# Where the first tile table is made in a sorted two-expert kernel: its steps move from group 6's router into group 7's, and ScalarE's last four pieces of work change order

## The edit

Three things change; no instruction is added or taken away but six fillers. On ACT `rough_rstd` of group 7 goes ahead of the ranks of group 6, and its exponentials ahead of the table copy:

```diff
+            rough_rstd(NG - 1)
             copy_rank(NG - 2)
+            exp_router(NG - 1)
             copy_table(0)
-            rough_rstd(NG - 1)
-            exp_router(NG - 1)
             nc.scalar.preload_act_table(ACT.Gelu)
             copy_rank(NG - 1)
```

On DVE the early steps leave `last_norms_and_second`, where bn_stats and norms of group 7 close up (cut; the rest of the function goes on in this way):

```diff
                 first_is(h)
                 sum_slots(i - 2)
-                early_1()
+                of_x1(i, 0)
                 exp_total(h)
                 store_slots(i - 2)
-                early_2()
+                of_x1(i, 1)
                 others(h)
-                of_x1(i, 0)
-                early_3()
+                of_x1(i, 2)
                 second_max(h)
...
                 pair_sides(h)
-                early_sum(4)
-                of_x1(i, 6)
+                norms_1(i)
                 pair_class(h)
-                early_5()
-                of_x1(i, 7)
+                norms_2(i)
                 pair_chosen(h)
-                early_6()
-                norms_1(i)
...
                 norms_3(i)
-                early_9()
```

and come behind it: early_1 to early_4 first, then one step after each step of group 7's router; the places of group 6 follow them:

```diff
+            early_1()
+            early_2()
+            early_3()
+            early_4()
+            exact_1(NG - 1)
+            early_sum(0)
+            exact_2(NG - 1)
+            early_sum(1)
...
+            gate_bias(NG - 1)
+            early_6()
...
+            first_place(NG - 1)
             early_10()
+            first_is(NG - 1)
             slots(NG - 2)
-            exact_1(NG - 1)
+            exp_total(NG - 1)
             sum_slots(NG - 2)
-            exact_2(NG - 1)
+            others(NG - 1)
             store_slots(NG - 2)
```

On PE sixteen fillers become ten:

```diff
             turn_table(0)
-            keep_busy_later(16)
+            keep_busy_later(10)
             count_ranks(NG - 1)
```

More of the change, by code:

```diff
@@ L981, in last_norms_and_second @@
                 sum_slots(i - 2)
-                early_1()
+                of_x1(i, 0)
                 exp_total(h)
                 store_slots(i - 2)
-                early_2()
+                of_x1(i, 1)
                 others(h)
-                of_x1(i, 0)
-                early_3()
+                of_x1(i, 2)
                 second_max(h)
-                of_x1(i, 1)
-                early_4()
+                of_x1(i, 3)
                 second_is(h)
-                early_sum(0)
-                of_x1(i, 2)
+                of_x1(i, 4)
                 second_keys(h)
-                early_sum(1)
-                of_x1(i, 3)
+                of_x1(i, 5)
                 second_place(h)
-                early_sum(2)
-                of_x1(i, 4)
+                of_x1(i, 6)
                 pair_order(h)
-                early_sum(3)
-                of_x1(i, 5)
+                of_x1(i, 7)
                 pair_sides(h)
-                early_sum(4)
-                of_x1(i, 6)
+                norms_1(i)
                 pair_class(h)
-                early_5()
-                of_x1(i, 7)
+                norms_2(i)
                 pair_chosen(h)
-                early_6()
-                norms_1(i)
-                early_7()
-                norms_2(i)
-                early_8()
                 norms_3(i)
-                early_9()
             nc.vector.memset(ones_bf[:, :], 1.0)
@@ L1064, in _ @@
                     last_norms_and_second()
+            early_1()
[6 more added lines that the diff above has]
+            early_sum(1)
+            exact_3(NG - 1)
+            early_sum(2)
+            exact_4(NG - 1)
+            early_sum(3)
+            gate_sum(NG - 1)
+            early_sum(4)
+            gate_scale(NG - 1)
+            early_5()
+            gate_bias(NG - 1)
+            early_6()
+            gate_max(NG - 1)
+            early_7()
+            gate_shift(NG - 1)
+            early_8()
+            first_keys(NG - 1)
+            early_9()
+            first_place(NG - 1)
             early_10()
+            first_is(NG - 1)
             slots(NG - 2)
-            exact_1(NG - 1)
+            exp_total(NG - 1)
             sum_slots(NG - 2)
-            exact_2(NG - 1)
+            others(NG - 1)
             store_slots(NG - 2)
[L1071 to L1082, removed]
             second_max(NG - 1)
```

## What the kernel has to compute

```python
def _L0_gnn_ref(h, adj, W, a):                       # h = layernorm(x)
    Wh = jnp.matmul(h, W)
    s1 = jnp.einsum('bnf,f->bn', Wh, a[:Fout, 0])
    s2 = jnp.einsum('bnf,f->bn', Wh, a[Fout:, 0])
    e = jax.nn.leaky_relu(s1[:, :, None] + s2[:, None, :], negative_slope=0.2)
    attn = jax.nn.softmax(jnp.where(adj > 0, e, NEG_INF), axis=2)
    return jnp.matmul(attn, Wh)

def _L0_ffn_ref(x, gate_w, gate_b, W1, b1, W2, b2):  # x = layernorm(x1)
    probs = jax.nn.softmax(xf @ gate_w + gate_b, axis=-1)
    top2_vals, top2_idx = jax.lax.top_k(probs, 2)
    cw = zeros.at[arange(N)[:, None], top2_idx].add(top2_vals)
    # for each expert: acc + we[:, None] * (gelu(xf @ w1 + b1) @ w2 + b2)

x = x + _L0_gnn_ref(_layernorm(x), adj, W, a)
x = x + _L0_ffn_ref(_layernorm(x), gate_w, gate_b, W1, b1, W2, b2)
```

## Where the time went without the edit

| | us |
|---|---|
| time, median of 3 runs (361.08 to 362.18) | 362.03 |
| time of the profiled execution | 361.37 |
| its span, first to last instruction | 359.5 |
| PE busy in the span | 310.7 (86%) |
| ACT busy | 249.4 (69%) |
| DVE busy | 244.4 (68%) |
| POOL busy | 178.8 (50%) |

### One profiled run, no edit

The page is one execution under the profiler, slowest core; times in us unless marked ns, Lnnn a source line. Parts: engine busy times, 40 slices in busy tenths (PEclk is TensorE's granted clock), DMA queues, the critical chain, the costliest instruction groups (busy, mean ns, idle before and its releaser), DMA issues.

```text
span 359.5 us, 9425 instructions
## 1 busy us (share of the span) xinstructions
PE 310.7 (86%) x2390; PEld 280.3 (78%) x2390; DVE 244.4 (68%) x1056; ACT 249.4 (69%) x796; POOL 178.8 (50%) x203
## 2 busy tenths in 40 slices
PE   6878598988898608599999999999999999999960
PEld 3667387777677404399899999999999999999960
DVE  5664979999988996657755666656665666566630
ACT  3568477766765411388788888888888888888830
POOL 4939200266466677757634544454444444444450
PEclk9989878898878976789999999999999999999995
DMA  6990321429911111432222212222222112121000
GB/s 190 284 292 13 111 70 50 124 61 206 131 54 38 47 54 53 104 77 86 78 66 58 63 47 54 67 60 67 69 61 70 48 53 64 49 51 50 4 0 0
DMA packets 42231, 28.07 MB, mean 78 GB/s; under 512 B 5188, under 2 KB 40030, under 8 KB 42182
## 3 DMA queue, kind: packets, MB, share of 16 engines
q1 hardware_dynamic: 37222, 18.69, 22.2%
q0 software_dynamic: 4960, 8.80, 8.2%
HBM read 16.78 MB, written 12.23 MB: 81 GB/s over the span
## 4 chain that ended last, share of the span: by engine, by line
PE 60%; DVE 24%; ACT 5%; issue 4%; POOL 3%; DMA 1%; POOLq 0%; DVEq 0%; ACTq 0%
PE at_ps L1385 24%; PE wh_ps L1364 23%; DVE rows L637 4%; PE at_ps L1383 3%; PE q_ps L1354 3%; PE at_ps L1292 2%; ACT probs L442 2%; DVE bn L657 2%; DVE less_max L615 2%; DVE lrelu L610 2%; PE q_ps L1284 2%; DVE bn L665 1%; DMA xin<-in_x 1%; PE wh_ps L1251 1%; POOL rstd_start L299 1%
## 5 line engine op out<-in xcount | busy, mean ns | idle before, releaser
L348 POOL DMA_INDIRECT out_x<-o_sb,xt x91 | 89.7, 986 | 98.7 <-DVE o_sb L1173 91.6
L548 ACT ACTIVATE hid<-wh_ps,pair_w 128x128 f32<-128x128 f32 x364 | 104.1, 368 | 24.1 <-PE wh_ps L1364 23.9
L1385 PE MATMUL at_ps<-experts,hid 128*128 x728 | 110.8, 287 | 0.0
L1364 PE MATMUL wh_ps<-xnT,pair_w 128*128 128x128 f32 x728 | 98.3, 279 | 0.1
L1385 PEld LDWEIGHTS at_ps<-experts,hid 128*128 128x128 f32 x728 | 96.1, 192 | 2.2
L341 POOL DMA_INDIRECT sorted_rows<-rows,pos x64 | 62.5, 976 | 60.9 <-DVE pos L838 43.5
L1364 PEld LDWEIGHTS wh_ps<-xnT,pair_w 128*128 128x128 f32 x728 | 90.2, 195 | 0.6 <-issue 0.4
L846 DVE COPY pair_w<-experts 128x258 f32 x182 | 55.0, 302 | 29.2 <-issue 20.4
L1170 DVE SCALAR_TENSOR_TENSOR o_sb<-at_ps,xt 128x128 f32<-128x128 f32 x91 | 31.9, 350 | 45.9 <-PE at_ps L1385 45.5
L557 ACT ACTIVATE xn<-xt 128x128 f32<-128x128 f32 x91 | 43.9, 484 | 0.1
L1383 PE MATMUL at_ps<-experts,ones_bf 65*128 x182 | 40.9, 225 | 0.2 <-ACT hid L548 0.2
(11 more groups left out here) (200 smaller groups left out, 391.4 us busy)
## 6 DMA issues: line engine op xcount, KB each, us to landing
xt<-sorted_rows SPq DMA_DIRECT2D x91, 66.5 KB, 1.9
xin<-in_x SPq DMA_DIRECT2D x8, 512.0 KB, 5.4
adj_sb<-in_adj SPq DMA_DIRECT2D x8, 512.0 KB, 5.3
sorted_rows<-no_row SPq DMA_DIRECT2D x1, 1862.0 KB, 19.9
out_x<-o_sb,xt POOLq DMA_INDIRECT x91
experts<-in_L_ffn_W SPq DMA_DIRECT2D x1, 1024.0 KB, 9.3
experts<-in_L_ffn_W SPq DMA_DIRECT2D x2, 512.0 KB, 8.7
sorted_rows<-rows,pos POOLq DMA_INDIRECT x64, 2.5
```

Of the source, the lines that this page charges most:

```text
L348: nc.gpsimd.indirect_dma_start(out=out_v, out_offset=bass.IndirectOffsetOnAxis(ap=xt[:, n % XR, TOK:TOK + 1].bitcast(I32), axis=0), in_=o_ ...
L548: last = nc.scalar.activation(hid[:, n % WR, q, :], wh_ps[:, n % WR, q * P:(q + 1) * P], ACT.Gelu, bias=pair_w[:, n % WR, k, B1 + c:B1 + c ...
L1364: last = nc.tensor.matmul(wh_ps[:, n % WR, q * P:(q + 1) * P], pair_w[:, n % WR, k, c * P:(c + 1) * P], xnT[:, n % 2, :], start=True, stop ...
L1385: last = nc.tensor.matmul(at_ps[:, n % 2, cols], hid[:, n % WR, k * HC + c, :], experts[:, bass.ds(e, 1), W2C + c * P:W2C + (c + 1) * P], ...
```

## Expected

PE bounds the tile loop, so its start counts: the first down-projection moves from 154.57 to 151.95, set by the fourth load. Less 2.6, 361.37 and 362.03 give 358.8 and 359.4; taken 359.1 us, range 358.0 to 361.0.

## Measured

The edit saved 0.78% of the run time.

The changed kernel takes 358.69 us (median; 358.20 to 359.62), the kernel before 362.11 (361.08 to 363.19) in the same comparison. The ratio is 0.9922, with a 95% interval of 0.9904 to 0.9940: 0.78% or 2.8 us faster. The two medians lie 3.4 us apart, which is inside that interval, near its larger end. The profiled execution took 358.87 us with a span of 357.1, 2.5 and 2.4 us less than before. This was forecast: 359.1 us, 2.6 less in the profile.

A forecast was written before the change was run, and what follows sets the result against it.

The forecast's parts named there:

- Group 6's half: DVE's work on group 6 loses the early steps: 2.0 us saved, last norm at 135.5.
- ACT and exact_1: ACT makes the rough deviation first, so DVE's last router starts at 136.4 against 140.92, 4.5 us earlier.
- The router with the early steps: DVE's last router holding 21 early instructions: 5.94 + 1.2 = 7.1 us, `chosen` at 143.5 instead of 146.86.
- The lower of the two prices: On DVE, an instruction that waits for nothing takes 0.11 us, against 0.19 at its whole duration; 21 take 2.3.
- The table: The first table comes later: PE turns it by 141.5, ACT's copy ends at 142.1; SP needs it at 144.16.
- The fillers: Ten filler matmuls in PE's queue take 3.6 us, end at 145.1 and hold the last count; 1.1 us lost.
- The loads: ACT's first GELU needs the fourth tile load: GELU at 150.75, first down-projection at 151.95, 2.6 us earlier.
- the landing: Time a tile load takes to arrive after SP sends it: 2.4 us; the fourth, sent at 147.85, lands at 150.35.
- The clock: PE works nearly without a hole from 140.1 to 146.8, so with the clock up it no longer binds GELU.
- The rival, half rate in the first tiles: PE's clock stays down, up-projections take 2.05 us each: down(0) about 152.8, gain 1.8 us, 359.6 to 360.2; chance 0.20.

The follow-up runs named there:

- the block run: The changed kernel with the 28 early instructions in one block ahead of the last router, not between its steps: 359.87 us, ratio 0.9933.
- the delay runs: SP's first tile load waits for two scatters more: in the changed kernel 362.28 us, ratio 1.0017; in the kernel before, ratio 1.0008.
- the repeated run: The changed kernel once more, unchanged, beside another kernel on one chip: 358.75 us, ratio 0.9915 to the kernel before.

## Review

### Why the prediction was right

The direction, the size and the mechanism held, step by step:

- *Group 6's half.* The last norm came at 134.71, forecast 135.5. The whole stretch ran 0.28 us earlier in this execution (its first_is at 130.20, before at 130.48), so 0.5 of the 0.8 us is mine: I took 2.0 us for the early steps, it was 2.5.
- *ACT and exact_1.* 135.82 against 136.4, 0.6 early: the norm's 0.8 less 0.2, for norm to exact_1 took 1.1 us where I had 0.9. DVE's seven early instructions took it and not ACT, whose deviation was there at 135.35.
- *The router with the early steps.* 142.91 - 135.82 = 7.09 us; forecast 7.1. The lower of the two prices (0.11 us an instruction) was right, and the block run shows the interleaving to be the reason. That it is met so closely is in part luck: from exact_1 to first_is the router grew by 0.7 us (2.91 to 3.62) where I had 0.9, and from there to `chosen`, with group 6's places in it, by 0.4 (3.03 to 3.47) where I had 0.3.
- *The table.* Its copy ended at 141.5 (forecast 142.1), 2.7 us ahead of SP's first load. It never became the bound.
- *The fillers.* 3.35 us for ten (forecast 3.6, between 2.6 and 4.2); they ended at 144.1, and held the count 0.7 us, not 1.1.
- *The loads.* First at 144.20 (forecast 144.26); GELU at 150.22 (forecast 150.75); down(0) at 151.49 (forecast 151.95). The term that was too large is the landing: the fourth load went out at 147.83 and ACT began on its tile 1.99 us later, where I had 2.4. That ACT would wait for loads is what the change turned on, and the delay runs show it.
- *The clock.* "PE no longer binds it, if the clock is up" was half right. PE did not start tile 0 at half rate: the first up-projection took 1.13 us. The rival, half rate in the first tiles, occurred in the profiled execution, but it began only with the second up-projection and took 0.7 us (3.00 against 2.32 from tile 0 to tile 1) where I had given it 0.8 ahead of the first down-projection; in the repeated run the clock stayed up. Its price and its chance cannot be told from one profile.

So the size was met partly by luck, as some errors went opposite ways: the start came 0.46 us earlier than worked out, and the half rate took 0.7 us back over tile 0, which left 2.33 us of lead at tile 1 against a forecast of 2.6.

What the prediction did not see is how little of DVE's part was needed. It says that the fillers take back 1.1 us of DVE's lead. The runs show that most of 3 us of that lead is slack: with ACT's order alone, 2.3 of the 2.8 us come by the ratios, and the moved steps bring the last 0.5, which no interval here tells from nothing. The moved steps without ACT's new order were not run, so what they would bring alone is open.

### What to carry to other kernels

When one chain is shortened, look for the chain beside it that was hidden, and work out where it would end; here it cut a gain of 4 us on DVE to 2.5 in the profile. The cheapest test of who binds is to delay one suspect by a known time in both kernels: 2.5 us cost 3.4 in one and 0.3 in the other. And an instruction's place in an engine's queue may cost more than its work: putting one small pair of activations ahead of two copies that wait was most of this change.

### What the runs showed of the hardware that was not expected

The granted clock of the same program in the same stretch (150 to 155 us) was 0.68 in one profiled execution and 1.00 in another, with the same work at nearly the same times. The idle time ahead of the first up-projection does not tell the two apart: PE sat idle for 1.97 and 0.79 us in the one, for 1.52 and 1.06 us in the other, and with sixteen fillers, where it was only 0.94 and 0.65 us, the stretch ran at 0.66. What decides it stays open. And a delay of a transfer can cost more than itself: 2.5 us of delay left PE idle for 4.71 us, the clock then stood at half, the first up-projection took 2.03 us instead of 1.13, and the kernel lost about 3.4 us.
